# Decays loaded in two transfers, half of a subtraction on GpSimd, and a new written order in a gated-delta and mixture-of-experts layer

## Chip, cores and metric

The kernel runs on the 8 cores of one Trainium2 chip. Each core computes 128 of the 1024 rows of the output. The metric is device time in microseconds (us) of the slowest core.

## What is computed

One transformer block on x of 1 x 1024 x 256, f32. Its core is a gated delta rule over 16 key heads with two value heads each (dimension 128), and behind it a mixture of 16 experts (top 4) with a shared one. Cut to what matters:

```
h = layernorm(x) * (1 + ca) + sa
q, k, v, z = split(h @ W_qkvz);  b, a = split(h @ W_ba)
q, k, v = silu(causal_conv4(q, k, v))            # 4 taps
alpha = exp(-exp(A_log) * softplus(a + dt_bias)); beta = sigmoid(b)
q, k = l2norm(q) * 128**-0.5, l2norm(k)
for t:                                           # per value head, S is 128 x 128
    S = S * alpha[t]
    S = S + k[t] (x) ((v[t] - S k[t]) * beta[t])
    o[t] = S q[t]
og = o * silu(z);  og = og * rsqrt(mean(og*og) + eps) * norm_weight
x = x + ga * (og @ W_out)
h = layernorm(x) * (1 + cb) + sb
x = x + gb * (shared(h) / 5 + moe(h) * 4 / 5)
```

## The kernel before

Each core takes the 1024 rows that end with its own 128 (rows before the sequence count as zero) and works through 16 rounds, one for each pair of value heads that share a key head (NP = 16). Time is cut into 8 chunks of 128 rows (C = 128). Inside a chunk the recurrence is a triangular system of 128 x 128; 16 of them (8 chunks x 2 heads) are handled in a round.

What a round does, by the names of the steps (`part` functions, one for each engine): `k`, `v0`, `v1`, `qz` project the normed input with weights `wq`. The projections of k and v are done in three passes, h_hi with w_hi, h_lo with w_hi and h_hi with w_lo: `h_hi` is the rounded input and `h_lo` what is left of it; ScalarE's `round` and POOL's `split` do the same to the weights. `k_conv`, `v0_conv`, `v1_conv`, `q_conv` add the other taps on VectorE. `nk` makes the key norms and the key factors `sj`; `kk` the products of keys with keys; ScalarE scales them by `sj` into `am`, and POOL's `triangle` multiplies `am` with the running decay products `lt`, which VectorE makes by four scans (`decays`, line 1111) from the decays that SyncE loads with one transfer of 1 MB (line 419). `wl` scales by the last decay, `kq` makes the products with the query.

The triangular systems are inverted in levels. The 16 x 16 blocks on the diagonal go to DRAM and back in another layout: `gather` (8 transfers, line 431), `blocks_in` (line 438), then `substitute` on VectorE in three pieces (lines 1263 to 1273), `blocks_out` (store of `block_inverses`, line 445), `scatter` (8 transfers into `xd`, line 457), and `turn` (line 1280), VectorE's transposes into `xc`. Levels `y0`, `u0`, `y1`, `u1`, `z0`, `zt`, `t1` and the products `g`, `xo` follow. Then comes the recurrence over the chunks, `gr`, `st`, `ks`, `r` seven times, and the output: `qs` and `pu` into one PSUM bank (`OB`), `o1`, `o2`, `squares`, `ot`, `ogt`, `wo`, `acc`.

The order of the steps on each engine is written out by hand: tables `PE_SLOTS`, `ACT_SLOTS`, `DVE_SLOTS`, `POOL_SLOTS`, `SP_SLOTS` give each step a slot, 100 slots to a round, and `order` sorts them. Entries with `@0` and `@15` are for the first and the last round. Steps with slots over 100 are worked on while the next round's are under way, so that three rounds overlap. Engines run their queues in order; a wait of a step (`Count.need`) holds back all that stands behind it. All transfers are issued by SyncE, in its own written order. On it, before: `gather`, `blocks_in` of round n, then `weights` of round n + 2 (one load of `wq`, line 405, then, once round n's taps are all added, three loads of taps `cw`, lines 410 to 412), `decays` of round n + 1 (which waits for `triangle`, `wl` and `kq` of round n), `blocks_out`, `out_weights` and `scatter` of round n.

Ahead of the rounds the input is normed and turned; VectorE and ScalarE each make one half of it (`hT`, halves 0 and 1), round it, and VectorE makes both halves of `h_lo` (lines 1088 and 1090), then the gates (`gates`, `beta`, `softplus`, `products`). Behind the rounds come the experts.

Of the kernel before, what the change touches and what calls it, by code (L numbers as in the profile page):

```python
# [54 lines left out]
    "gate_rows": (-218,), "decays_turned": (-24,), "products_turned": (76,), "k": (49, 57), "v0": (67, 71),  # L55
# [17 lines left out]
    "exps": (-18,), "decay": (30,), "round": (32,), "k": (48, 59), "v0": (68, 85), "k_silu": (92,),  # L73
# [14 lines left out]
}  # L88
DVE_SLOTS = {
    "gates": (-222,), "residual_gates": (16,), "softplus": (-75, -70, -8), "beta": (-184,), "products": (60,),  # L90
    "tables": (117,), "k_conv": (74, 77, 80), "nk": (91, 94, 98), "decays": (83, 83, 86, 101), "wl": (162,),
    "v0_conv": (98, 110, 117), "v1_conv": (130, 138, 160), "q_conv": (136, 141, 144), "kq": (155,),
    "substitute": (145, 154, 164), "turn": (191, 192), "y0": (202, 209), "u0": (213, 215), "turn_again": (214, 217),
# [11 lines left out]
}  # L105
POOL_SLOTS = {
    "split": (137,), "triangle": (212, 224), "roots": (261,), "scale": (479,), "split@0": (111,),
    "triangle@0": (182, 195), "roots@0": (273,), "scale@0": (465,), "split@15": (156,), "triangle@15": (185, 246),
    "roots@15": (249,), "scale@15": (448,),
}  # L110
SP_SLOTS = {
    "weights": (-60,), "decays": (51,), "gather": (107,), "blocks_in": (125,), "out_weights": (180,),
# [4 lines left out]
}  # L117


# [1380 lines left out]
```

## Time and profile before

| | us |
|---|---|
| runs (3) | 795.84 to 799.76, median 799.6 |
| the profiled execution, its own time | 794.48 |
| its span, slowest core (5) | 792.6 |
| spans of the other cores | 781.9 to 792.1 |
| TensorE busy in the span | 693.5 (88%) |
| VectorE | 650.7 (82%) |
| ScalarE | 610.4 (77%) |
| POOL | 172.2 (22%) |

The times of single instructions come from one execution, that of the second line, on core 5. PE is TensorE, DVE is VectorE, ACT is ScalarE, POOL is GpSimd, SPq the DMA queue that SyncE feeds. Line numbers are those of the kernel before. A duration of an SPq row is that of the issue, not of the transfer; the transfer has landed when the one that waits for it can go on. An idle engine costs nothing where it isn't on the chain that ends last.

### The profile page before, as it was taken

Reading aid. Unit: us, or ns where it says so; the run is one execution under the profiler, and the core shown is the slowest. Engines: PE = TensorE matmul, PEld = TensorE weight load, DVE = VectorE, ACT = ScalarE, POOL = GpSimd, SP = SyncE. Lnnn points to the kernel's source line nnn. Section 1 sums busy time; section 2 is a strip of 40 time slices with the busy share of each in tenths; the row PEclk is TensorE's granted clock in tenths of the full one; section 3 lists DMA queues with packets and bytes.
Section 4 is the critical chain, followed back from the end, with each engine's and each line's share of the span. In section 5 each row is a group of like instructions: output and inputs, shape, how many; then the busy total and the mean of one; then the engine's idle time right before and its main releaser. Section 6 shows DMA issues by size and latency. Waiting matters only on the chain.

```text
span 792.6 us, 27294 instructions; the slowest of 8 cores (781.9 to 792.6 us)
## 1 busy us (share of the span) xinstructions
PE 693.5 (88%) x11270; PEld 613.5 (77%) x11270; DVE 650.7 (82%) x1700; ACT 610.4 (77%) x1531; POOL 172.2 (22%) x136
## 2 busy tenths in 40 slices
PE   3466688999999999999999999999999999799577
PEld 3445567888888888888888888889888988788477
DVE  4868787989889898999899989899989999854535
ACT  0344588998989898999898989899998999666031
POOL 1004131323131314141414131323232222100100
PEclk9877799999999999999999999999999999799979
DMA  7020423222313131413131313131312212013920
GB/s 204 28 65 10 113 63 89 56 81 56 82 37 101 23 112 13 123 14 123 15 122 16 122 15 86 48 82 55 89 49 60 77 41 57 15 29 86 249 73 7
DMA packets 112076, 55.26 MB, mean 70 GB/s; under 512 B 81712, under 2 KB 105648, under 8 KB 109904
## 3 DMA queue, kind: packets, MB, share of 16 engines
q1 hardware_dynamic: 111952, 53.51, 25.9%
q8 instruction: 89, 1.46, 0.8%
q14 instruction: 35, 0.29, 0.1%
HBM read 49.03 MB, written 4.46 MB: 67 GB/s over the span
## 4 chain that ended last, share of the span: by engine, by line
PE 30%; DVE 27%; DMA 14%; ACT 11%; SPq 9%; issue 7%; POOL 2%; DVEq 0%; ACTq 0%
DVE cacc L1236 5%; PE bank L562 5%; DMA block_inverses<-xg 4%; DVE pg L1270 4%; DVE xg L1273 4%; ACT km L953 3%; PE bank L756 3%; ACT am L908 3%; PE bank L725 3%; SPq L457 3%; PE bank L813 3%; DMA nt<-diagonal_blocks 2%; PE bank L572 2%; DVE rr L1310 2%; SPq L431 2%
## 5 line engine op out<-in xcount | busy, mean ns | idle before, releaser
L1236 DVE SCALAR_TENSOR_TENSOR cacc<-xpad,cw,cacc 128x1024 f32<-128x1024 f32 x96 | 132.0, 1376 | 3.3 <-ACT cacc L888 2.8
L1434 POOL TENSOR_TENSOR am<-am,lt 128x1024 f32<-128x1024 f32 x32 | 76.8, 2400 | 148.1 <-DVE lt L1111 128.3
L756 PE MATMUL bank<-st,kT 128*128 128x128 f32 x448 | 78.4, 298 | 15.2 <-DVE st L1324 12.9
L908 ACT ACTIVATE am<-bank,sj 128x128 f32<-128x128 f32 x256 | 71.3, 439 | 26.3 <-DVE sj L1218 18.5
L756 PEld LDWEIGHTS bank<-st,kT 128*128 128x128 f32 x448 | 63.6, 193 | 28.3 <-DVE st L1324 21.8
L1111 DVE TENSOR_TENSOR_SCAN lt<-lt,cst 128x512 f32<-128x512 f32 x64 | 74.8, 1207 | 7.8 <-DMA lt<-decays 7.8
L1310 DVE SCALAR_TENSOR_TENSOR rr<-bank,tab,vp 128x128 f32<-128x128 f32 x224 | 68.1, 344 | 14.5 <-PE bank L756 14.2
L887 ACT ACTIVATE xpad<-bank 128x512 f32<-128x512 f32 x96 | 59.9, 624 | 23.3 <-PE bank L562 21.5
L562 PE MATMUL bank<-h_hi,w_hi 128*128 128x512 f32 x192 | 72.1, 458 | 4.0 <-POOL w_lo L1426 3.2
L953 ACT ACTIVATE km<-bank,wl 128x128 f32<-128x128 f32 x224 | 62.6, 417 | 7.5 <-PE bank L673 7.5
L888 ACT ACTIVATE cacc<-bank,cw 128x512 f32<-128x512 f32 x96 | 68.4, 712 | 0.0
L749 PE MATMUL bank<-rr,gk 128*128 128x128 f32 x384 | 63.6, 289 | 2.9 <-DVE rr L1310 2.9
L1324 DVE SCALAR_TENSOR_TENSOR st<-st,tab,bank 128x128 f32<-128x128 f32 x192 | 57.6, 341 | 9.4 <-PE bank L749 9.2
L749 PEld LDWEIGHTS bank<-rr,gk 128*128 128x128 f32 x384 | 55.5, 192 | 10.5 <-DVE rr L1310 3.4
L1198 DVE SCALAR_TENSOR_TENSOR cacc<-xpad,cw,cacc 128x1024 f32<-128x1024 f32 x48 | 61.5, 1282 | 1.6 <-ACT cacc L888 0.5
L562 PE MATMUL bank<-h_lo,w_hi 128*128 128x512 f32 x192 | 62.8, 409 | 0.0
L562 PE MATMUL bank<-h_hi,w_lo 128*128 128x512 f32 x192 | 61.7, 403 | 0.0
L1438 POOL TENSOR_TENSOR nk<-nk,half 128x8 f32<-128x8 f32 x16 | 26.3, 1645 | 160.5 <-DVE nk L1251 160.5
L725 PE MATMUL bank<-km,xf 128*128 128x128 f32 x448 | 59.0, 278 | 0.0
L961 ACT ACTIVATE xf<-xc 32x256 f32<-32x256 f32 x128 | 53.0, 414 | 4.1 <-DVE xc L1293 2.5
L941 ACT ACTIVATE vp<-bank,nk 128x256 f32<-128x256 f32 x128 | 53.7, 482 | 2.8 <-DVE rr L1310 2.5
L725 PEld LDWEIGHTS bank<-km,xf 128*128 128x128 f32 x448 | 53.7, 192 | 1.0
(218 smaller groups left out, 1653.9 us busy)
## 6 DMA issues: line engine op xcount, KB each, us to landing
lt<-decays SPq DMA_DIRECT2D x16, 1024.0 KB, 5.8
wq<-in_L_attn_W_qkvz SPq DMA_DIRECT2D x16, 768.0 KB, 4.9
wo<-in_L_attn_W_out SPq DMA_DIRECT2D x16, 256.0 KB, 4.6
diagonal_blocks<-am SPq DMA_DIRECT2D x128, 16.0 KB, 1.7
nt<-diagonal_blocks SPq DMA_DIRECT2D x16, 128.0 KB, 2.4
block_inverses<-xg SPq DMA_DIRECT2D x16, 128.0 KB, 4.3
xd<-block_inverses SPq DMA_DIRECT2D x128, 16.0 KB, 2.1
am<-in_L_ffn_we SPq DMA_DIRECT2D x2, 1024.0 KB, 11.5
```

Of the source, the lines that this page charges most:

```text
L562: last = PE.matmul(b[:, :], w[:, k, col - KCOL:col - KCOL + 128], h[:, k, 512 * q:512 * (q + 1)], start=(i == 0), stop=(i == len(parts) - 1))
L725: last = PE.matmul(b[:, C * (u % 4):C * (u % 4 + 1)], xf[:, u, :], km[:, u, :], start=True, stop=True)
L749: PE.matmul(STEP[h][:, C:2 * C], gk[n % 2][:, NC * h + c, :], rr[:, h, :] if c else vp[n % 2][:, c, h, :], start=True, stop=True).then_inc ...
L756: PE.matmul(STEP[h][:, 0:C], keys[:, c, :], st[:, h, :], start=True, stop=True).then_inc(ks_full.sem, 1)
L888: A(cacc[t][:, 512 * j:512 * (j + 1)], b, ACT.Copy, scale=cw[n % 2][:, tap, TAPS - 1:TAPS]).then_inc(copied.sem, 1)
L908: last = A(am[n % 2][:, NC * h + c, :], b[:, C * i:C * (i + 1)], ACT.Copy, scale=sj[:, h, c:c + 1])
L953: last = A(km[:, NC * h + c, :], b[:, C * (c % 4):C * (c % 4 + 1)], ACT.Copy, scale=wl[n % 2][:, h, c:c + 1])
L1111: V.tensor_tensor_scan(d, d, cst[:, C_ID:C_ID + 512], 0.0, ALU.mult, ALU.add).then_inc(lt_ready.sem, 1)
L1198: V.scalar_tensor_tensor(out=cacc[0][:, :], in0=xpad[0][:, j:j + T], scalar=taps[:, 0, j:j + 1], in1=cacc[0][:, :], op0=ALU.mult, op1=ALU. ...
L1236: V.scalar_tensor_tensor(out=cacc[1 + h][:, :], in0=xpad[1 + h][:, j:j + T], scalar=taps[:, 2 + h, j:j + 1], in1=cacc[1 + h][:, :], op0=AL ...
L1310: V.scalar_tensor_tensor(out=rr[:, h, :], in0=STEP[h][:, 0:C], scalar=tab[:, n, 0, h, c:c + 1], in1=vp[n % 2][:, c, h, :], op0=ALU.mult, o ...
L1434: P.tensor_tensor(own, own, decay, ALU.mult).then_inc(am_ready.sem, 1)
```

## The change

Five things. SyncE loads the decays of a round as two transfers with a semaphore each, slots 0 to 3 and 4 to 15 of the 16, and VectorE's first scan waits for the first, the others for the second. The subtraction for half 0 of `h_lo` moves from VectorE to POOL, and TensorE's first projections wait for three parts in place of two. ScalarE's copy of `pu`'s product (`o1`) waits for `qs` too. And all five tables of slots have new numbers. The new numbers change the order on the engines as follows. In the rounds 1 to 13: on SyncE `decays` of round n + 1 goes ahead of `weights` of round n + 2, and `scatter` ahead of `out_weights`; on TensorE the second `kt` ahead of the fourth `ks`, the fifth `ks` ahead of the second `y1` and the first `k` of a later round, the last `vt` ahead of the second `g`; on ScalarE `z0` ahead of the first `k`, `o1` ahead of the second `vt`, `ogt` ahead of the last `vt`; on VectorE the reciprocal of `nk` ahead of the first `st`, the second `u0` ahead of the first `turn_again`, the last `v0_conv` ahead of the second `turn_again`, `wl` ahead of the last `st`, and the first scan of `decays` between `o1` and `o2`. POOL's order is the same. In round 0 `v0_conv` pieces 0 and 1 go ahead of the scans 0 and 1, and `kt` earlier; in round 14 `blocks_out` goes ahead of the last `decays`.

```diff
@@ SP_SLOTS (the other tables change in the same way)
-    "weights": (-60,), "decays": (51,), "gather": (107,), "blocks_in": (125,), "out_weights": (180,),
-    "blocks_out": (171,), "scatter": (195,), "weights@0": (-55,), "decays@0": (99,), "gather@0": (104,),
+    "weights": (-38,), "decays": (27,), "gather": (112,), "blocks_in": (117,), "out_weights": (207,),
+    "blocks_out": (165,), "scatter": (189,), "weights@0": (-44,), "decays@0": (76,), "gather@0": (109,),
...
-        al_in = counted("decays_loaded", 16)
+        al_in = [counted(f"decays_loaded{q}", 16) for q in range(2)]
...
-                sp.dma_start(lt[:, :, :], bc(al_v[n:n + 1], [128, NU, C])).then_inc(al_in.sem, 16)
+                for q, (lo, hi) in enumerate(((0, 4), (4, NU))):
+                    sp.dma_start(lt[:, lo:hi, :], bc(al_v[n:n + 1, lo:hi], [128, hi - lo, C])).then_inc(al_in[q].sem, 16)
...
-                        pe.wait_ge(flag("h_split"), 2)
+                        pe.wait_ge(flag("h_split"), 3)
...
                     pu_full.need(act, n, 1)
+                    qs_full.need(act, n, 1)
                     o2_ready.need(act, n - 1, 1)
...
-            V.tensor_tensor(h_lo[:, 1, :], hT[:, 1, :], h_hi[:, 1, :], ALU.subtract)
-            dve.wait_ge(flag("h_rounded"), 1)
-            V.tensor_tensor(h_lo[:, 0, :], hT[:, 0, :], h_hi[:, 0, :], ALU.subtract).then_inc(flag("h_split"), 1)
+            V.tensor_tensor(h_lo[:, 1, :], hT[:, 1, :], h_hi[:, 1, :], ALU.subtract).then_inc(flag("h_split"), 1)
...
-                al_in.need(dve, n, 16)
+                al_in[min(q, 1)].need(dve, n, 16)
...
             rstds(0, NC)
+            pool.wait_ge(flag("hT_ready0"), NC)
+            pool.wait_ge(flag("h_rounded"), 1)
+            P.tensor_tensor(h_lo[:, 0, :], hT[:, 0, :], h_hi[:, 0, :], ALU.subtract).then_inc(flag("h_split"), 1)
```

## Rows read from the trace of the kernel before

**Rows 1.** Busy us of PE, PEld, DVE, ACT, POOL (instructions), clock, DMA share, GB/s.

```profile
384.00:424.00 40.00, 38.66 (x687) 34.51 (x686) 36.56 (x97) 36.74 (x93) 10.48 (x8) 1.00 0.25 68
```

**Rows 2.** The page: chain that ended last, shares of the span.

```profile
PE 30%; DVE 27%; DMA 14%; ACT 11%; SPq 9%; issue 7%; POOL 2%; DVEq 0%; ACTq 0%
```

**Rows 3.** VectorE's longest wait in 100 to 660 us: total, times, longest.

```profile
DVE xc L1280 <- DMA xd<-block_inverses: 20.8, 13, 2.7
```

**Rows 4.** SyncE's queue in order of time, round 1: start, us of issue.

```profile
123.61 0.34 SPq L410 DMA_DIRECT2D cw<-in_L_attn_conv_w  x1
...
126.33 0.33 SPq L445 DMA_DIRECT2D block_inverses<-xg  x1
...
131.68 3.74 SPq L457 DMA_DIRECT2D xd<-block_inverses  x8
```

**Rows 5.** The same queue, round 13.

```profile
611.30 0.34 SPq L410 DMA_DIRECT2D cw<-in_L_attn_conv_w  x1
...
618.57 3.76 SPq L457 DMA_DIRECT2D xd<-block_inverses  x8
```

**Rows 6.** The same queue, round 8.

```profile
397.51 0.40 SPq L405 DMA_DIRECT2D wq<-in_L_attn_W_qkvz  x1
406.87 0.34 SPq L410 DMA_DIRECT2D cw<-in_L_attn_conv_w  x1
...
408.26 0.41 SPq L419 DMA_DIRECT2D lt<-decays  x1
410.11 0.33 SPq L445 DMA_DIRECT2D block_inverses<-xg  x1
...
415.10 3.75 SPq L457 DMA_DIRECT2D xd<-block_inverses  x8
```

**Rows 7.** The same queue, rounds 14 and 15.

```profile
651.29 0.34 SPq L419 DMA_DIRECT2D lt<-decays  x1
653.99 0.32 SPq L445 DMA_DIRECT2D block_inverses<-xg  x1
...
656.58 4.56 SPq L457 DMA_DIRECT2D xd<-block_inverses  x8
...
698.14 0.34 SPq L445 DMA_DIRECT2D block_inverses<-xg  x1
...
699.91 3.76 SPq L457 DMA_DIRECT2D xd<-block_inverses  x8
```

**Rows 8.** Stretches as in rows 1; the last two numbers are DMA share, GB/s.

```profile
79.40:82.60 3.20, 0.00 (x0) 0.00 (x0) 2.84 (x14) 2.07 (x4) 0.00 (x0) 0.77 0.95 270
82.60:83.40 0.80, 0.50 (x2) 0.51 (x3) 0.68 (x4) 0.80 (x3) 0.00 (x0) 0.50 0.24 17
...
412.00:413.00 1.00, 0.92 (x7) 0.56 (x7) 1.00 (x1) 0.98 (x4) 0.00 (x0) 1.00 1.07 418
```

**Rows 9.** The head in order of time, ScalarE and VectorE.

```profile
24.43 1.06 ACT L842 ACTIVATE h_hi<-vp 128x1024 fp32r<-128x1024 f32 x1
...
26.85 1.22 DVE L1090 TENSOR_TENSOR h_lo<-vp,h_hi 128x1024 fp32r<-128x1024 f32 x1
...
60.36 1.23 DVE L1111 TENSOR_TENSOR_SCAN lt<-lt,cst 128x512 f32<-128x512 f32 x1 [6.67 <-DMA lt<-decays]
...
64.22 0.17 DVE L1218 TENSOR_TENSOR sj<-tab,nk 128x16 f32<-128x16 f32 x1
```

**Rows 10.** `o2` on VectorE and `ot` on TensorE, in order of time, round 7.

```profile
414.99 0.42 DVE L1341 TENSOR_TENSOR o<-o,sz 128x256 f32<-128x256 f32 x1
...
417.32 0.38 PE L779 MATMUL bank<-cst,o 128*128 128x128 f32 x2
```

**Rows 11.** POOL's triangle beside a tap on VectorE; all taps, ns min/median/max.

```profile
384.63 2.39 POOL L1434 TENSOR_TENSOR am<-am,lt 128x1024 f32<-128x1024 f32 x1 [4.78 <-DVE lt L1111]
...
386.23 1.88 DVE L1236 SCALAR_TENSOR_TENSOR cacc<-xpad,cw,cacc 128x1024 f32<-128x1024 f32 x1
...
L1236 DVE SCALAR_TENSOR_TENSOR cacc<-xpad,cw,cacc x96: 1258/1278/3371, 61.5 to 692.3; 128x1024 f32<-128x1024 f32 x96
```

More of the change, by code:

```diff
@@ L54 @@
 PE_SLOTS = {
-    "gate_rows": (-218,), "decays_turned": (-24,), "products_turned": (76,), "k": (49, 57), "v0": (67, 71),
[14 rows of a table removed]
+    "gate_rows": (-278,), "decays_turned": (-45,), "products_turned": (59,), "k": (51, 57), "v0": (65, 71),
[14 rows of a table added]
     "wo@15": (550,),
@@ L72 @@
 ACT_SLOTS = {
-    "exps": (-18,), "decay": (30,), "round": (32,), "k": (48, 59), "v0": (68, 85), "k_silu": (92,),
[14 rows of a table removed]
+    "exps": (-10,), "decay": (32,), "round": (31,), "k": (48, 59), "v0": (66, 85), "k_silu": (92,),
[14 rows of a table added]
 }
 DVE_SLOTS = {
[L90 to L93, printed above, removed]
[11 rows of a table removed]
+    "gates": (-194,), "residual_gates": (-25,), "softplus": (-108, -74, -38), "beta": (-150,), "products": (46,),
+    "tables": (122,), "k_conv": (75, 78, 79), "nk": (91, 92, 96), "decays": (82, 83, 86, 101), "wl": (159,),
+    "v0_conv": (98, 110, 116), "v1_conv": (130, 140, 157), "q_conv": (136, 141, 144), "kq": (155,),
+    "substitute": (145, 149, 164), "turn": (191, 192), "y0": (204, 209), "u0": (213, 214), "turn_again": (215, 218),
[11 rows of a table added]
 }
 POOL_SLOTS = {
-    "split": (137,), "triangle": (212, 224), "roots": (261,), "scale": (479,), "split@0": (111,),
-    "triangle@0": (182, 195), "roots@0": (273,), "scale@0": (465,), "split@15": (156,), "triangle@15": (185, 246),
-    "roots@15": (249,), "scale@15": (448,),
+    "split": (148,), "triangle": (215, 242), "roots": (272,), "scale": (480,), "split@0": (118,),
+    "triangle@0": (183, 188), "roots@0": (313,), "scale@0": (510,), "split@15": (148,), "triangle@15": (185, 251),
+    "roots@15": (270,), "scale@15": (408,),
 }
 SP_SLOTS = {
-    "weights": (-60,), "decays": (51,), "gather": (107,), "blocks_in": (125,), "out_weights": (180,),
[4 rows of a table removed]
+    "weights": (-38,), "decays": (27,), "gather": (112,), "blocks_in": (117,), "out_weights": (207,),
[4 rows of a table added]
 }
```

84 rows, old and new, of tables (ACT_SLOTS, DVE_SLOTS, PE_SLOTS, SP_SLOTS) are left out of this document.

## Prediction

> **What bounds the kernel now.** I read the busy times of a middle stretch, then the shares of the chain that ended last, then who waited for whom, and last the order of time on VectorE and on SyncE's DMA queue. In the middle TensorE is busy 38.7 of 40 us at full clock and VectorE 36.6 [rows 1], so there is little idle time to win. Still the chain takes 14% of the span in DMA and 9% in SyncE's queue [rows 2]. The waits say where: VectorE's longest is for the blocks that come back from DRAM (`turn`), 13 times in 560 us, once a round, 20.8 us in all, so 1.6 us each [rows 3]. The round is thus a loop: `turn`, key factors, scaled triangles, `gather`, `blocks_in`, substitution, `blocks_out`, `scatter`, `turn`. The stores of inverses of rounds 1 and 14 start at 126.33 and 653.99, 13 rounds apart, 40.6 us each [rows 4, 7].
>
> **The store in its queue.** In round 8 SyncE issues `wq` at 397.51, the first tap load at 406.87, the decays at 408.26, the store of inverses at 410.11; the scatter, which waits for the store, starts at 415.10, 5.0 us later [rows 6]. In round 15, with nothing queued ahead, that takes 1.8 us (698.14 to 699.91), and in round 14, with the decays issued 2.7 us before the store, 2.6 us, which is 5.3 us after the decays' issue [rows 7]. In round 8 it is 6.8 us after it, behind three tap loads as well: those cost 1.5. So the store comes when what lies ahead of it is through. From the first tap load to the scatter it is 8.07 us in round 1 [rows 4] and 7.27 in round 13 [rows 5]; these are the first and last of 13 such pairs, whose mean is 7.8. The Trainium skill (DMA: Bandwidth & Descriptors, section on queues, rings and completion order) has the descriptors of a queue consumed in ring order on each engine; by that rule the store pays for whatever is issued ahead of it, which speaks against this change. The trace agrees with its 5.0, 2.6 and 1.8 us.
>
> **1. Decays ahead of the next weights (SyncE), rounds 1 to 13.** The decays wait for `wl`, which now stands on VectorE right behind the last tap of v1, the one that the tap loads waited for; so they go out at the old time of the first tap load plus 0.1 us. `wq` (768 KB) and the three tap loads come behind them in program order: `wq` leaves the idle queue time at 397.5 and now lies between the decays and the store. Its reader, `round`, comes most of a round later and doesn't notice. The new path, counted from the old first tap load: 0.1, and 5.3 for decays and store with no taps ahead [rows 7], and `wq`, and taps. `wq` at least 1.9 us (786 KB at the 418 GB/s of a full microsecond), at most 3.2 (the stretch that it fills alone in round 0) [rows 8]; I take 2.5, as behind a running transfer part of its slow start is hidden. Taps: in round 0 they were issued while `wq` was flowing, and the traffic behind it was 17 GB/s for 0.8 us [rows 8]; so 0 to 0.8, taken 0.3. Sum 0.1 + 5.3 + 2.5 + 0.3 = 8.2 against 7.8: **+0.4 us per round**, bounds 7.3 (-0.5) and 9.4 (+1.6). VectorE waits at `turn` in every round, so this moves it. Where the round grows TensorE's own work takes over a part: I count three quarters of a loss, half of a gain (TensorE has 1.3 us of idle time in 40). 13 x 0.4 x 0.75 = **+3.9 us**, bounds -0.5 x 13 x 0.5 = -3 and 1.6 x 13 = +21. The split costs one more issue, 0.4 us [rows 6], on a queue that waits for the substitution next anyway (1.85 us lie between the issues of decays and store); if that room is gone, the store is issued that much later, but it lies behind `wq` all the same. `scatter` ahead of `out_weights` saves nothing: SyncE issued the latter while it waited for the store.
>
> **2. Last rounds.** The store of round 14 goes ahead of the decays of round 15 and should take 1.8 us in place of 2.6 [rows 7]: **-0.5** after what TensorE keeps (0 to -0.8).
>
> **3. The low part on POOL, in the head.** VectorE loses one subtraction of 1.22 us on its chain and could start its gates 1.14 us earlier, at 26.85 [rows 9]. POOL takes some 2.4 us for it, as for its other 128x1024 operation [rows 11], has nothing else to do before `split`, and is done long before the gates are; nobody waits for it. But it isn't free for VectorE: at 386.23, while POOL's triangle ran until 387.0, a tap with two SBUF inputs took 1.88 us against a median of 1.28 and ended 1.1 us after POOL did, and the slowest tap took 3.37 [rows 11]. POOL's subtraction is ready when ScalarE's rounding ends, at 25.5 [rows 9]; VectorE's remaining one starts 1.14 us ahead of 26.85, at 25.7. If POOL is first, it ends at 25.6 + 2.4 = 28.0 and VectorE's 1.1 us after that, at 29.1, where both were done at 28.0: **+1.1 us**. Bounds: -1.1 (no disturbance) and +2.1 (VectorE first, and its next such operation held as long as the slowest tap, 3.37 - 1.28). The Trainium skill (SBUF — State Buffer, the single rule on the shared port pair) has the later of the two engines fully blocked until the first one's instruction ends. The row at 386.23 agrees.
>
> **4. First decays.** VectorE idles 6.67 us before its first scan, which needs all 1024 KB and starts at 60.36 [rows 9]. Now that scan needs a quarter of them, and the two v0 taps that stood behind and between the scans fill the wait too. Only the second scan needs the second transfer. The key factors, at 64.22 now, come at 60.4 + one scan 1.2 + 0.5 for norm, reciprocal and product = 62.1: **-2.1 us**. Bounds 0 (TensorE's norms or item 3 decide) and -3.3 (the whole chain up to the load is early as well).
>
> **5. Waits and orders.** ScalarE's `o1` waits for `qs` too, and behind it the squares and copies of its round are queued: TensorE does `qs` ahead of `pu` in all rounds but the first, so 0 there and at most 0.5 in round 0. A scan (1.2 us) now stands between `o1` and `o2` on VectorE: `o2` ends at 416.6 in place of 415.4, while its reader on TensorE started at 417.32 [rows 10]. That is 0.7 us of cover; without it 0.5 us a round. `ks` of chunk 5 ahead of a projection, a key turn ahead of another `ks`, ScalarE's `z0` ahead of a copy and VectorE's swaps change who waits inside a round, but VectorE's next wait is `turn` and takes up what they bring. I count 0, bounds -4 and +4 in all (0.3 a round, a quarter of TensorE's idle time [rows 1]). The clock is at full in the middle and isn't expected to move.
>
> **Sum.** +3.9 - 0.5 + 1.1 - 2.1 = **+2.4 us**. The profiled execution took 794.5 us (its span 792.6), which gives 796.9; the runs shown have a median 5.1 us above it, 799.6, so the median should be 799.6 + 2.4 = **802**.
>
> **Rivals.** *A, the late store decides (slower).* `wq` and taps in front cost near their upper bounds; from +0.9 us a round (`wq` 2.8, taps 0.5) nothing of it is taken up by TensorE and all 13 rounds pay. At +1.3: 13 x 1.3 - 1.5 = +15, 815. For it: the wait at `turn` in every round. Against: the decays start 1.4 us earlier and free of the taps. *B, the earlier decays outweigh `wq` (faster).* With `wq` at 1.9 and no cost of taps the store comes 0.5 us earlier: -3; with no disturbance of VectorE in the head (-1.1) and -2 from the orders: -3 - 0.5 - 1.1 - 2.1 - 2 = -9, 791. Against: TensorE's 1.3 us of idle time. *C, the store comes when it came,* the two shifts cancel: 799.6 - 1.5 = 798, the head and round 14 alone.
>
> **How the numbers follow.** Forecast (store later by 0.1 to 0.9 us) 0.42, range 797 to 808; A 0.28, 809 to 820; B 0.17, 789 to 796; C 0.13. Over 0.5% is 4.0 us, about what a measurement of this kernel can tell from no change. Faster: B and two thirds of C, as C's range reaches to 794: 0.17 + 0.09 = 0.26. Slower: A and a quarter of the forecast, 0.38. Same: 0.36. Leaving a tenth out on each side gives 792 to 817.
>
> **What the profile would show.** Right: `wq` issued within 1 us behind the decays, some 2 us ahead of the store; the scatter 8 to 8.5 us behind the last tap of v1; `turn` waiting some 2 us; rounds near 40.9 us; VectorE's subtraction at 25.7 well over 1.23 us; the first key factors a good us earlier. Wrong: a store that lands as soon as now or sooner (C, B), one that takes over 6 us (A), a new wait ahead of `ot` or `substitute`.

## The result and the profile after

The changed kernel takes 824.1 us (median of 4 runs, 820.8 to 831.0) beside 799.6 us for the kernel before (median of 3) on the same chip: ratio 1.033, 95% interval 1.024 to 1.043. Any of these kernels is now and then some per cent longer while the cores of one die run at a lower clock; such executions are left out of the ratios (here one of the kernel before, 816.1 us). It is slower, by some 24 us where 2 were forecast, and lies above the range that was given. The profiled execution took 822.4 us, its span 820.2 on the slowest core (1); the other cores have 809.0 to 819.4. All rows of after are of core 1 where nothing else is said.

First the page of after: its busy times, the chain that ended last, and the landing times of three transfers.

```profile
PE 706.4 (86%) x11270; PEld 622.2 (76%) x11270; DVE 647.1 (79%) x1699; ACT 607.0 (74%) x1531; POOL 173.4 (21%) x137
...
DVE 30%; DMA 21%; PE 19%; SPq 16%; issue 7%; ACT 5%; POOL 1%; DVEq 0%; ACTq 0%
DMA block_inverses<-xg 10%; DVE cacc L1236 8%; SPq L458 6%; DMA xd<-block_inverses 4%; PE bank L563 3%; DVE pg L1270 3%; DVE xg L1273 3%; DVE rr L1310 3%; PE bank L573 3%; DVE st L1324 3%; ACT am L909 3%; PE bank L814 3%; PE bank L757 2%; SPq L432 2%; DMA nt<-diagonal_blocks 2%
...
wq<-in_L_attn_W_qkvz SPq DMA_DIRECT2D x16, 768.0 KB, 7.5
lt<-decays SPq DMA_DIRECT2D x16, 768.0 KB, 6.3
lt<-decays SPq DMA_DIRECT2D x16, 256.0 KB, 3.9
...
block_inverses<-xg SPq DMA_DIRECT2D x16, 128.0 KB, 5.7
```

The engines did much the same work in the longer span. What grew is the share of the chain in DMA, from 14% to 21%, and in SyncE's queue, from 9% to 16% [rows 2]; a tenth of the span passes in the store of the inverses alone. The waits of VectorE (first line) and of SyncE's queue, 100 to 660 us (engine, what it waited for: us in all, times, longest), answer to [rows 3]:

```profile
DVE xc L1280 <- DMA xd<-block_inverses: 54.8, 14, 5.4
```

```profile
SPq L458 <- DMA block_inverses<-xg: 67.0, 13, 5.8
...
SPq L446 <- DVE xg L1273: 0.2, 1, 0.2
```

`turn` waits 3.9 us each time where it waited 1.6. And the last line is new in kind: the store (line 446) waits for the substitution once, for 0.2 us. Before, it did so 13 times, 16.4 us in all:

```profile
SPq L445 <- DVE xg L1273: 16.4, 13, 2.3
```

So SyncE, which used to stand ready for the store, now comes to it late; on the other cores it waits there in 0 to 5 rounds. The order of time on its queue shows it, rounds 1, 8 and 14 (start, us of issue), beside [rows 4, 6, 7]:

```profile
125.89 0.81 SPq L420 DMA_DIRECT2D lt<-decays  x2
126.82 0.38 SPq L405 DMA_DIRECT2D wq<-in_L_attn_W_qkvz  x1
127.38 0.33 SPq L410 DMA_DIRECT2D cw<-in_L_attn_conv_w  x1
...
129.07 0.46 SPq L446 DMA_DIRECT2D block_inverses<-xg  x1
134.72 4.65 SPq L458 DMA_DIRECT2D xd<-block_inverses  x8
...
421.05 0.92 SPq L420 DMA_DIRECT2D lt<-decays  x2
422.07 0.38 SPq L405 DMA_DIRECT2D wq<-in_L_attn_W_qkvz  x1
422.63 0.34 SPq L410 DMA_DIRECT2D cw<-in_L_attn_conv_w  x1
423.01 0.58 SPq L411 DMA_DIRECT2D cw<-in_L_attn_conv_w  x1
423.63 1.22 SPq L412 DMA_DIRECT2D cw<-in_L_attn_conv_w  x1
424.95 0.41 SPq L446 DMA_DIRECT2D block_inverses<-xg  x1
430.56 3.75 SPq L458 DMA_DIRECT2D xd<-block_inverses  x8
...
681.08 0.34 SPq L446 DMA_DIRECT2D block_inverses<-xg  x1
681.51 0.87 SPq L420 DMA_DIRECT2D lt<-decays  x2
682.83 3.74 SPq L458 DMA_DIRECT2D xd<-block_inverses  x8
```

And VectorE around round 8's store:

```profile
419.63 1.27 DVE L1236 SCALAR_TENSOR_TENSOR cacc<-xpad,cw,cacc 128x1024 f32<-128x1024 f32 x1
420.82 0.20 DVE L1227 TENSOR_TENSOR wl<-sj,lt 128x16 f32<-128x16 f32 x1
...
424.05 0.19 DVE L1273 TENSOR_TENSOR xg<-xg,pg 128x14 f32<-128x14 f32 x1
...
437.14 0.45 DVE L1280 STREAM_TRANSPOSE xc<-xd 128x256 f32<-128x256 f32 x1 [4.34 <-DMA xd<-block_inverses]
```

The last tap of v1 ends at 420.9 and `wl` 0.1 later; the decays leave at once, as foreseen. From the tap's end to the scatter it is 9.7 us, where the prediction had 8.2 for the new kernel and 7.8 for the old. The substitution ends at 424.24 but the store goes out at 424.95, behind the third tap load, whose issue took 1.22 us. The stores of rounds 1 and 14, at 129.07 and 681.08, are 552.0 us apart: 42.5 us a round against 40.6.

**Where the 24 us are.** The same points were read on all eight cores; their means, in us (a round: store to store; path: from the first of the tap loads or decays issued ahead of the store to the scatter):

| | before | after |
|---|---|---|
| start to the store of round 0 | 86.0 | 86.3 |
| to the store of round 1 | 38.0 | 39.4 |
| 13 rounds, store 1 to store 14 | 527.4 | 550.0 |
| one of them | 40.57 | 42.31 |
| store 14 to store 15 | 43.9 | 44.0 |
| from there to the end | 92.8 | 95.9 |
| path | 7.5 | 9.2 |
| store to scatter | 4.31 | 5.70 |

22.6 of the 27.4 us between the mean spans lie in the 13 middle rounds.

### The profile page after: what moved, and what is told of

It is laid out like the page before. It is cut to its first block, busy times and chain, and to the rows that moved or that the text cites. A ratio compares the mean times of both kernels' runs of the same rounds, so it can differ in the third digit from the quotient of the medians.

```text
span 820.2 us, 27314 instructions; the slowest of 8 cores (809.0 to 820.2 us)
## 1 busy us (share of the span) xinstructions
PE 706.4 (86%) x11270; PEld 622.2 (76%) x11270; DVE 647.1 (79%) x1699; ACT 607.0 (74%) x1531; POOL 173.4 (21%) x137
## 4 chain that ended last, share of the span: by engine, by line
DVE 30%; DMA 21%; PE 19%; SPq 16%; issue 7%; ACT 5%; POOL 1%; DVEq 0%; ACTq 0%
DMA block_inverses<-xg 10%; DVE cacc L1236 8%; SPq L458 6%; DMA xd<-block_inverses 4%; PE bank L563 3%; DVE pg L1270 3%; DVE xg L1273 3%; DVE rr L1310 3%; PE bank L573 3%; DVE st L1324 3%; ACT am L909 3%; PE bank L814 3%; PE bank L757 2%; SPq L432 2%; DMA nt<-diagonal_blocks 2%
## 5 line engine op out<-in xcount | busy, mean ns | idle before, releaser
L757 PE MATMUL bank<-st,kT 128*128 128x128 f32 x448 | 80.7, 303 | 29.5 <-DVE st L1322 21.9
L757 PEld LDWEIGHTS bank<-st,kT 128*128 128x128 f32 x448 | 62.9, 193 | 39.9 <-DVE st L1322 24.7
L563 PE MATMUL bank<-h_lo,w_hi 128*128 128x512 f32 x192 | 64.2, 418 | 0.0
L563 PE MATMUL bank<-h_hi,w_lo 128*128 128x512 f32 x192 | 64.0, 416 | 0.0
L573 PE MATMUL bank<-xc,am 32*32 32x32 f32 x3072 | 46.3, 197 | 14.7 <-DVE xc L1280 6.0
L1280 DVE STREAM_TRANSPOSE xc<-xd 128x256 f32<-128x256 f32 x32 | 13.5, 434 | 56.5 <-DMA xd<-block_inverses 56.5
L573 PEld LDWEIGHTS bank<-xc,am 32*32 32x32 f32 x3072 | 40.4, 109 | 21.3 <-issue 11.1
```

What stands on the lines that cost most here:

```text
L563: last = PE.matmul(b[:, :], w[:, k, col - KCOL:col - KCOL + 128], h[:, k, 512 * q:512 * (q + 1)], start=(i == 0), stop=(i == len(parts) - 1))
L573: last = PE.matmul(b[p + shift:p + shift + QB, at + QB * i:at + QB * (i + 1)], lhs(u, p), rhs(u, p), start=True, stop=True)
L757: PE.matmul(STEP[h][:, 0:C], keys[:, c, :], st[:, h, :], start=True, stop=True).then_inc(ks_full.sem, 1)
```

## The experiments

The theory after reading this: `wq` between decays and store makes the store land later, and the split of the decays adds to it. The rivals: the split or the queue order alone does it all; VectorE held by POOL in the head; the new engine orders. Each kernel is named by what it differs in; ratios are to the kernel before, run beside it on the same chip (its medians 797.3, 796.0 and 797.9 in the three sets), with 95% intervals; they aren't quite the quotients of the medians (0.985 against 0.990 in run 11, where they differ most). "Mean" is over rounds 1 to 13 and the eight cores.

**1. SyncE's order alone.** The kernel before with the new `SP_SLOTS`:

```diff
-    "weights": (-60,), "decays": (51,), "gather": (107,), "blocks_in": (125,), "out_weights": (180,),
-    "blocks_out": (171,), "scatter": (195,), "weights@0": (-55,), "decays@0": (99,), "gather@0": (104,),
+    "weights": (-38,), "decays": (27,), "gather": (112,), "blocks_in": (117,), "out_weights": (207,),
+    "blocks_out": (165,), "scatter": (189,), "weights@0": (-44,), "decays@0": (76,), "gather@0": (109,),
...
```

> The kernel before with SyncE's new order alone (decays ahead of the next weights, scatter ahead of out_weights; one transfer of decays, all else as before). Queue theory (wq and the tap loads ahead of the store of inverses make every round longer): store to scatter 5.5 us or more in place of 4.4 in the mean of rounds 1 to 13, rounds of about 42 us, some +18 to +24 us, 818 to 824. Split theory (the second transfer of decays is what fills the queue): half of that at most, 805 to 810. Order theory (the new orders on TensorE, ScalarE and VectorE lose by themselves): within 4 us of the kernel before, 796 to 804.

Measured: 818.8 us, ratio 1.026 (1.022 to 1.031). Decays to scatter 8.4 us (mean), store to scatter 5.4, a round 42.0 us. Its waits:

```profile
DVE xc L1280 <- DMA xd<-block_inverses: 45.9, 14, 6.3
```

Most of the loss is here, with one transfer of decays and all other orders old.

**2. The same the other way round.** The changed kernel with the old `SP_SLOTS`; the split, POOL's part and the new orders stay.

> The changed kernel with SyncE's order of before (the split of the decays, POOL's subtraction and the other four orders stay). Queue theory: nearly all of the loss is gone, 798 to 803, rounds of 40.6 us, wait at turn 1.6 us. Split theory: 808 to 815, store to scatter still over 5 us. Order theory: 815 to 824.

Measured: 806.4 us, 1.011 (1.006 to 1.016). It gives back 18 of the 24 us, not all, and lies between what the queue alone (up to 803) and the split alone (from 808) would give: something else costs 1.1%.

**3. The changed kernel with one transfer of decays.**

```diff
...
-                for q, (lo, hi) in enumerate(((0, 4), (4, NU))):
-                    sp.dma_start(lt[:, lo:hi, :], bc(al_v[n:n + 1, lo:hi], [128, hi - lo, C])).then_inc(al_in[q].sem, 16)
+                sp.dma_start(lt[:, :, :], bc(al_v[n:n + 1], [128, NU, C])).then_inc(al_in.sem, 16)
...
-                al_in[min(q, 1)].need(dve, n, 16)
+                al_in.need(dve, n, 16)
```

> The changed kernel with the decays of a round in one transfer. Queue theory: the loss of the rounds stays, and the first round's scan waits longer again (2 us), so 822 to 828. Split theory: decays issue to scatter falls from 9.5 us towards 8.2 and 13 rounds give back 10 us or more, 808 to 815.

Measured: 810.4 us, 1.016 (1.011 to 1.020), 14 us under the changed kernel. Decays to scatter 8.3 us (mean) where the changed kernel has 9.2. So the split, counted at nothing in the prediction, costs 0.9 us of each round's path. The store comes less late too; SyncE waits for the substitution in 7 of 13 rounds again. Its wait, and below it VectorE's at `turn`:

```profile
SPq L445 <- DVE xg L1272: 4.6, 7, 0.8
```

```profile
DVE xc L1279 <- DMA xd<-block_inverses: 38.4, 14, 4.5
```

**4. The changed kernel with both subtractions on VectorE.**

```diff
-            V.tensor_tensor(h_lo[:, 1, :], hT[:, 1, :], h_hi[:, 1, :], ALU.subtract).then_inc(flag("h_split"), 1)
+            V.tensor_tensor(h_lo[:, 1, :], hT[:, 1, :], h_hi[:, 1, :], ALU.subtract)
+            dve.wait_ge(flag("h_rounded"), 1)
+            V.tensor_tensor(h_lo[:, 0, :], hT[:, 0, :], h_hi[:, 0, :], ALU.subtract).then_inc(flag("h_split"), 1)
...
-            P.tensor_tensor(h_lo[:, 0, :], hT[:, 0, :], h_hi[:, 0, :], ALU.subtract).then_inc(flag("h_split"), 1)
```

> The changed kernel with both subtractions of the low part on VectorE as before. Holding theory (VectorE's subtraction took 3.26 us beside POOL's): VectorE is done with the low part 1 us earlier, -1 us, 823. If POOL's part cost nothing or helped: +1 us, 825. Neither is over what this measurement can tell; the trace of the head decides.

Measured: 823.5 us, 1.030 (1.024 to 1.036); the changed kernel has 1.033 (1.024 to 1.043). No difference that can be told. The traces do show what POOL does to VectorE, in both directions, POOL and VectorE of the changed kernel, core 1:

```profile
25.67 2.49 POOL L1422 TENSOR_TENSOR h_lo<-vp,h_hi 128x1024 fp32r<-128x1024 f32 x1 [9.18 <-ACT h_hi L843]
...
25.98 3.26 DVE L1090 TENSOR_TENSOR h_lo<-vp,h_hi 128x1024 fp32r<-128x1024 f32 x1
29.16 0.41 DVE L1127 COPY gk<-bank 128x256 f32<-128x256 f32 x1
```

The same two engines on core 2, where they began together:

```profile
25.01 3.43 POOL L1422 TENSOR_TENSOR h_lo<-vp,h_hi 128x1024 fp32r<-128x1024 f32 x1 [10.32 <-ACT h_hi L843]
...
25.01 1.23 DVE L1090 TENSOR_TENSOR h_lo<-vp,h_hi 128x1024 fp32r<-128x1024 f32 x1
26.34 0.42 DVE L1127 COPY gk<-bank 128x256 f32<-128x256 f32 x1
```

On six cores POOL is ahead by 0.2 to 0.3 us and VectorE's subtraction takes 3.26 us in place of 1.22: POOL ends at 28.16, and VectorE at 29.24, 1.1 us later. On two cores VectorE is not held, and POOL's takes 3.4 us in place of 2.5. From VectorE's rounding to the gates it is 3.0 us with both on VectorE, 3.9 with POOL first, 2.0 with VectorE first (5.25 in a few cores of every kernel, where the gates wait for TensorE). In the whole no difference shows. The rule of the Trainium skill that the prediction drew on (SBUF — State Buffer, section "Who interferes with whom", on the shared port pair) has the later engine blocked until the first one's instruction ends. Both traces agree: VectorE ends 1.1 us behind POOL's end, and POOL's takes 3.43 in place of 2.49 us.

**5. The split alone.** The kernel before with the two transfers of the change, and nothing else of it.

> The kernel before with the decays of a round in two transfers, nothing else. Split theory (two transfers of short rows hold the queue longer than one): decays issue to scatter 6.0 + 0.8 = 6.8 us, and with three quarters of it paid 13 times +8 us, less 1 to 2 in the first round where the scan starts earlier: 803 to 806. If the split only costs its issue: 796 to 799, faster by the first round's gain.

Measured: 803.4 us, 1.012 (1.008 to 1.016). Decays to scatter 6.9 us (mean) against 6.0, a round 41.5 us against 40.6. VectorE's wait at `turn`, then the store's line on the page:

```profile
DVE xc L1281 <- DMA xd<-block_inverses: 35.1, 13, 5.3
```

```profile
block_inverses<-xg SPq DMA_DIRECT2D x16, 128.0 KB, 5.2
```

The store lands 5.2 us after its issue (median); on the page of before it is 4.3. In both it leaves 1.7 us behind the decays' issue (mean), so what is paid isn't SyncE's time for the second issue.

```profile
block_inverses<-xg SPq DMA_DIRECT2D x16, 128.0 KB, 4.3
```

**6. The engine orders alone.** The kernel before with the new tables of TensorE, ScalarE, VectorE and POOL and the wait of `o1`.

> The kernel before with the new orders of TensorE, ScalarE and VectorE (and the second wait of ScalarE's output copy), SyncE's order, the transfers and the low part as before. If the new orders are neutral by themselves: 796 to 800, rounds 40.6 us. If they gain (rounds of the changed kernel with one transfer were 0.8 us shorter than with SyncE's order alone): 788 to 793. If they lose: over 802.

Measured: 793.8 us beside 796.0, 0.999 (0.996 to 1.003): no difference that can be told. Its mean round is 40.3 us against 40.6.

**7. The tap loads behind the scatter.** The kernel before; `wq` keeps its old place, only the loads of taps move:

```diff
 SP_SLOTS = {
+    "taps": (-4,),
     "weights": (-60,), "decays": (51,), "gather": (107,), "blocks_in": (125,), "out_weights": (180,),
```

> The kernel before with the three tap loads of round n + 2 issued behind the scatter in place of ahead of the decays; wq stays early. Queue theory: the decays go out about 1.3 us earlier and have no taps ahead (1.5 us), so the store lands as soon as the substitution allows, 2.6 us in place of 4.3; the wait at turn goes and rounds fall to where TensorE's work ends them, 39.3 to 39.8: 782 to 790, faster than both kernels. If the store's time isn't set by what is queued ahead of it: 797 to 801.

Measured: 787.1 us, 0.990 (0.986 to 0.994). Store to scatter 2.8 us (mean) against 4.3. The queue in round 8 and the DMA in the microseconds after the decays' issue (last two numbers: DMA share, GB/s):

```profile
407.08 0.33 SPq L423 DMA_DIRECT2D lt<-decays  x1
409.78 0.32 SPq L449 DMA_DIRECT2D block_inverses<-xg  x1
...
412.37 3.74 SPq L461 DMA_DIRECT2D xd<-block_inverses  x8
416.27 0.35 SPq L414 DMA_DIRECT2D cw<-in_L_attn_conv_w  x1
```

```profile
408.00:409.00 1.00, 1.00 (x12) 1.00 (x11) 0.86 (x5) 1.00 (x3) 0.00 (x0) 1.00 0.85 229
409.00:410.00 1.00, 1.00 (x7) 0.82 (x6) 0.90 (x6) 1.00 (x3) 0.00 (x0) 1.00 1.01 418
```

With nothing ahead of them the decays flow at 418 GB/s some 2 us after their issue. In round 8 of the kernel before, issued at 408.26 behind the taps, they did so at 412 [rows 6, 8]; that round is a slow one (6.8 us from the decays to the scatter, where the mean is 6.0), and over the 13 rounds of all cores the third microsecond after the issue has 378 GB/s here and 327 there. The tap loads, 8 KB in all, made the old kernel's store land 1.5 us later behind its issue. Most of that is the 1.5 us (mean) between the first tap load's issue and the decays', as from the decays to the scatter it is 5.5 us here and 6.0 there. The round gets 0.5 us of it, 40.1 against 40.6. This is a better place for the tap loads than either kernel has.

**8. The changed kernel with `wq` back in the queue's idle time,** some 11 us ahead of the decays; tap loads between decays and store, the split kept.

```diff
-    "weights": (-38,), "decays": (27,), "gather": (112,), "blocks_in": (117,), "out_weights": (207,),
+    "weights": (-80,), "taps": (-38,), "decays": (27,), "gather": (112,), "blocks_in": (117,), "out_weights": (207,),
...
```

> The changed kernel with wq of the next but one round issued ahead of the decays again, while the queue is idle; its tap loads stay behind the decays. If wq's 768 KB in front of the store are what costs: decays issue to scatter falls from 9.2 by 2.4 to 6.8 us, store to scatter to 4, rounds to 40.5: 798 to 804. If the tap loads' small packets or the number of issues in a row cost it: less than half of that, 810 to 820.

Measured: 789.6 us, 0.994 (0.990 to 0.997). Decays to scatter 6.7 us (mean), 2.5 less than in the changed kernel: that is the price of `wq` in this place, and it is the size that the prediction took. The time is below the 798 to 804 that was expected, and the mean round is 39.9 us. Decays ahead of the taps, with nothing large between them and the store, gain more than the split costs; with `wq` there they lose. What part of this gain over the kernel before comes from the new engine orders, which this kernel has too, isn't shown.

**9. Two transfers in round 0 alone.** The kernel before with

```diff
...
+                for q, (lo, hi) in enumerate(((0, 4), (4, NU)) if n == 0 else ((0, NU),)):
...
+                al_in[min(q, 1) if n == 0 else 0].need(dve, n, 16)
```

> The kernel before, with two transfers of decays in round 0 alone and one in every later round. Theory (the split costs about 0.9 us in each round in which the store of inverses stands behind it, and wins about 1.6 us once, in the head): store and scatter of rounds 1 to 13 as before, 4.3 us apart, rounds of 40.6 us, and the time 1 to 3 us under before, ratio 0.996 to 1.000. Rival (the loss of the split-only run of 7.3 us comes from its other order of waits on VectorE in the head, or from the second semaphore): about +7 us here as well.

Measured: 797.4 us, 0.999 (0.995 to 1.003). Store to scatter 4.3 us as before. The loss of run 5 is gone, so it isn't a matter of the head or of the second semaphore. The gain in the head is too small to be told: up to the store of round 0 this kernel and that of run 5 differ only in the load of round 1's decays, some 3 us ahead of that store, and the mean of the eight cores was 85.5 us here, 84.4 there, 86.0 before.

**10. Two equal transfers** in every round of the kernel before, `((0, 8), (8, NU))`.

> The kernel before, with the decays of each round as two transfers of equal size, slots 0 to 7 and 8 to 15, 4 KB for each partition. Theory one (it is the number of transfers): decays to scatter 6.9 us as with a quarter and three quarters, time +7 us, ratio 1.009. Theory two (it is the short rows of 2 KB of the first quarter, which move slower for each byte): rows of 4 KB cost half of it or less, +0 to +4 us.

Measured: 803.9 us, 1.006 (1.003 to 1.009); decays to scatter 6.7 us, against 6.9 for a quarter and three quarters and 6.0 for one. Most of the price on the path stays (0.7 of 0.9 us), so most of it is that there are two transfers and not the short rows of the first quarter. In the time it is less clear: 0.6% against 1.2%, and a round of 41.1 us against 41.5 and 40.6, which is 0.6 of 0.9 us and lies between the two theories. In one round 8 each of these two kernels, DMA share and GB/s from the second microsecond after the issue of the decays, first a quarter and three quarters (issued at 418.46), then two halves (415.57):

```profile
420.00:421.00 1.00, 1.00 (x10) 0.96 (x9) 1.00 (x2) 0.94 (x3) 0.00 (x0) 1.00 0.29 76
421.00:422.00 1.00, 1.00 (x10) 0.86 (x8) 0.96 (x2) 1.00 (x3) 0.00 (x0) 1.00 0.49 180
422.00:423.00 1.00, 0.93 (x9) 0.53 (x7) 0.96 (x2) 0.98 (x4) 0.00 (x0) 1.00 1.03 412
```

```profile
417.00:418.00 1.00, 1.00 (x8) 0.87 (x7) 1.00 (x3) 0.94 (x3) 0.00 (x0) 1.00 0.49 184
418.00:419.00 1.00, 1.00 (x11) 0.87 (x9) 0.96 (x2) 1.00 (x3) 0.00 (x0) 1.00 0.39 152
419.00:420.00 1.00, 0.93 (x7) 0.69 (x8) 0.96 (x2) 0.98 (x4) 0.00 (x0) 1.00 0.94 381
```

In these two rounds the DMA engines are half idle while the first of the two is under way, and the full rate comes some 3.5 us after the issue. One round proves little, as in round 8 of the kernel before it came as late with one transfer (412 behind 408.26). The means over the 13 rounds of all cores show the difference, in GB/s by microsecond from the decays' issue:

| | 2nd | 3rd | 4th | 5th | decays to scatter, us |
|---|---|---|---|---|---|
| one transfer (before) | 205 | 327 | 310 | 342 | 6.0 |
| a quarter and three quarters | 112 | 166 | 297 | 356 | 6.9 |
| two halves | 207 | 149 | 263 | 365 | 6.7 |

With two transfers the third microsecond moves half as much as with one, and a rate well over 300 GB/s comes in the fifth in place of the third. The engines aren't idle for it: their mean share in that microsecond is 0.78 and 0.82, against 0.96 with one.

**11 and 12. Two more versions that beat both kernels.** The kernel before with the new orders of the four engines and the wait of `o1`, the tap loads behind the scatter as in run 7, one transfer of decays; and the same with two transfers in round 0 alone.

> The kernel before with the new orders of TensorE, ScalarE and VectorE and the wait of o1, one transfer of decays, the new weights at their old place in the idle time of the queue, and the three loads of taps behind the scatter. No part of the SyncE order or the split of the changed kernel. Expected: store to scatter 2.8 us and no wait at turn, as with the taps last in the old orders (787 us). If the new orders are worth something once the wait at turn is gone, under 786; if they are worth nothing there either, 786 to 789; over 790 if they only did no harm because the wait at turn covered them.

> The kernel of the run above, with two transfers of decays in round 0 alone. Theory: 1 to 3 us under the run above, since the head wins and the rounds do not pay. Rival: no difference, if the head is bound by TensorE's norms and not by the first decays.

Measured: 789.6 us, 0.985 (0.981 to 0.990), and 787.3 us, 0.983 (0.977 to 0.988). Both are faster than both kernels. By the medians the ratios are 0.990 and 0.987. What `turn` still waits for in the first of them, 100 to 660 us, and the shares of its chain:

```profile
DVE xc L1286 <- DMA xd<-block_inverses: 2.6, 2, 1.5
```

```profile
PE 53%; DVE 24%; ACT 8%; DMA 5%; SPq 5%; issue 4%; POOL 1%; ACTq 0%; DVEq 0%
```

The wait is all but gone, and over half of the chain is TensorE's. Whether the new orders are worth something once it is gone stays open: 0.985 and the 0.990 of run 7 have intervals that overlap, and the wait of run 7 was small already (10.8 us in all). So does the 2.3 us of the split in round 0, with 4 runs on each side.

## Why the prediction was wrong

**What bounds the kernel** was right: the loop through the store of inverses, with `turn` waiting in every round. Everything that moved the store's landing by 0.7 us or more moved the time, in both directions, and the two kernels that left it about in place (runs 6 and 9) took the old time.

**1. Decays ahead of the next weights, +0.4 us per round: mis-sized; this is the step that failed.** Measured: 1.7 us per round (42.31 against 40.57), 22.6 us over 13 rounds in place of 3.9. The term that was most too small is the second transfer of decays, counted at nothing. By terms:
- The old path, taken as 7.8 us from core 5, is 7.5 as the mean of the cores (7.2 to 7.8). 0.3 of the loss. The slowest core is no mean, and by it the old kernel's path looked longer than it is.
- `wq` at 2.5 us was right: 2.5 by run 8 against the changed kernel. With one transfer of decays the new path is 8.3 to 8.4 us plus the 0.1 from the tap's end, where 8.2 was said. Another 0.2 to 0.3, put down to taps and issue.
- The split, taken for one more issue of 0.4 us that is hidden, was 0.9 us on the path and not hidden (9.2 against 8.3; 6.9 against 6.0 in run 5). The prediction counted what it costs SyncE to issue the second transfer, at nothing, and had no term for what it costs the queue to carry it. Round 14's pair of decays and store, from which the 5.3 us for decays and store came [rows 7], has one transfer, and the sum took it over for two. (The mean of the cores is 5.1 there.)
- The room in which the issue was to hide was gone too. The prediction looked at the 1.85 us between the issues of decays and store. Into these went the second transfer, `wq` and three tap loads, and SyncE waited for the substitution once where it had waited 13 times; in round 8 the store left 0.7 us late. The prediction held that this costs nothing, as the store "lies behind `wq` all the same". The traces speak against that: of the changed kernel's 104 stores (13 rounds, 8 cores) the third that left latest (4.0 us behind the decays on the mean) has its scatter at 9.8 us, and the third that left earliest (3.2 us) at 8.9. That the late issue is the cause wasn't tried by a run.
- With the 0.4 that was forecast, the 0.3, the 0.2 to 0.3 and the 0.9 make 1.8 to 1.9 us; the path grew by 1.8.
- The reading that three tap loads "cost 1.5" behind the decays' issue came from one slow round on the slowest core; by run 7 it is 0.5 us (6.0 against 5.5). The sum didn't use it.
- Three quarters of a later `turn` passed on was about right: its wait grew by 2.1 us on the mean (1.5 to 3.6), the round by 1.7, which is 0.8.

Experiments 1 and 5 share it out: the order alone 2.6%, the split alone 1.2%, together 3.8% against 3.3% measured.

**2. Round 14, -0.5: right in its mechanism.** With the store ahead of the decays it lands in 1.75 us (681.08 to 682.83); 1.8 was said. The stretch from store 14 to store 15 didn't get shorter, though (43.9 and 44.0), so it bought nothing.

**3. The low part on POOL, +1.1: right on most cores where POOL is first,** +0.9 us up to the gates, and -1.0 where VectorE is. The branch with VectorE first was priced wrong: it was the bound of +2.1, and is the gain. In the total it doesn't show (run 4).

**4. First decays, -2.1: not confirmed.** The first scan waited 3.7 us for its load in place of 6.7, with a v0 tap done ahead of it, and the key factors came at 63.6 against 64.2 [rows 9]. Runs 5 and 9 put the gain up to the first store between 0.4 and 1.6 us, with as much scatter between these two nearly equal heads.

**5. Waits and orders, 0: right** for the middle (run 6). But from the store of round 15 to the end the changed kernel takes 3.1 us more than before (mean), and the other kernels that share its new engine orders for round 15 take 0.9 to 3.8 more. One part can be seen: the store of round 15 takes 2.9 us to the scatter (mean) where it took 1.8, with nothing issued ahead of it for 15 us. All kernels with the new engine orders have 2.4 us or more there, and all others 1.8, SyncE's new order alone (run 1) too. Why wasn't tried.

**The rivals.** A was the right one: the late store decides and all 13 rounds pay, and its condition (from +0.9 us a round) held, though the sign set for it, a store that takes over 6 us, wasn't reached (5.7 us in the mean). The other signs went past what was said: the scatter 9.3 us behind the last tap of v1 (8 to 8.5), `turn` waiting 3.6 us on the mean (2), rounds of 42.3 us (40.9), the key factors 0.6 us earlier ("a good us"). But A's reasons, `wq` at 2.8 and taps at 0.5, were not what made it so, and at 1.7 us its price lay beyond its worked value of 1.3. Its top at 820 and the range's at 817 were too low: no case had a term for the split on the path, and none had the 3.1 us at the end.

## What to carry to other kernels

In this kernel the transfer that somebody waited for at the end of a round paid for each transfer issued ahead of it in its queue, by its count as well as by its bytes: 2.5 us for 768 KB, 0.9 us for having two transfers where one would do, 1.5 us for three loads of taps of 8 KB in all, most of it the time to issue them. Look for the idle time of the queue and put there, or behind the awaited one, all that nobody waits for; split a load at most where the early half is awaited, here in round 0, and there the gain was too small to be told. When an issuing engine no longer shows a wait ahead of the store it feeds, it has become late: that line of the waits shows it (here from 13 waits to 1).

## What was not expected of the hardware

- Two transfers in place of one, with the same bytes and all issued by one engine, moved whatever was behind them by 0.7 (two halves) to 0.9 us (a quarter and three quarters). Why the DMA engines move half as much meanwhile is not settled.
- Single issues, 0.34 to 0.43 us as a rule, now and then take far longer: the third tap load at 423.63 took 1.22 us behind the decays and `wq`. A full queue isn't shown to be the cause, as a tap load of run 5 took 1.20 us with only another tap load issued in the 10 us ahead of it.
- POOL and VectorE hold each other both ways: on such a pair of 128 x 1024 subtractions the one that comes second takes as much longer as if it waited until the other is through (VectorE's 3.26 us in place of 1.22, POOL's 3.43 in place of 2.49), and less than 0.2 us in the start decides which.
